# Softmax row sums from ScalarE's accumulators, and GpSimd's scaling of the probabilities moved ahead of the inverse deviations

## What was changed

The four exponentials of a unit also write their row sums (accum_out), and VectorE no longer reduces the probabilities; the reciprocal of the sums now follows directly behind the scaling of the heads, and one wait for VectorE's own reduction goes. GpSimd scales the probabilities of s-17 before it does the statistics of s-14, not after.

```diff
@@ exponent (ScalarE)
                 for h in range(4):
-                    r = e.activation(PR[:, n % 2, h, :], pscore[:, h * P:(h + 1) * P], ACT.Exp, bias=negmax[:, n % 2, h:h + 1])
+                    r = e.activation(PR[:, n % 2, h, :], pscore[:, h * P:(h + 1) * P], ACT.Exp, bias=negmax[:, n % 2, h:h + 1],
+                                     accum_out=rowsum[:, n % 2, h:h + 1])
                 r.then_inc(s_exp.sem, 1)
@@ VectorE
-            def sum_probs(e, n):
+            def invert_sums(e, n):
                 e.wait_ge(*s_exp(n + 1))
-                if n >= 2:
-                    e.wait_ge(*s_prob(n - 1))
-                dve_own.did(e.tensor_reduce(rowsum[:, n % 2, :], PR[:, n % 2, :, :], AXX, ALU.add))
-                return dve_own.all()
+                e.reciprocal(rowsum[:, n % 2, :], rowsum[:, n % 2, :]).then_inc(s_inv.sem, 1)
@@ vector
                     if 0 <= s - 15 < N:
                         norm(e, s - 15)
+                    if 0 <= s - 17 < N:
+                        invert_sums(e, s - 17)
...
-                    summed = sum_probs(e, s - 17) if 0 <= s - 17 < N else None
                     if out:
                         round_out(e, s - 19, 1)
-                    if summed:
-                        e.wait_ge(*summed)
-                        e.reciprocal(rowsum[:, (s - 17) % 2, :], rowsum[:, (s - 17) % 2, :]).then_inc(s_inv.sem, 1)
-                    if out:
                         round_out(e, s - 19, 2)
@@ gpsimd
                 for s in range(END):
                     n, r = s - 17, s % J
-                    if 0 <= s - 14 < N:
-                        statistics(e, s - 14)
                     if 0 <= n < N:
                         e.wait_ge(*s_inv(n + 1))
                         e.tensor_tensor(PR[:, n % 2, :, :], PR[:, n % 2, :, :], bc(rowsum[:, n % 2, :], 2, P),
                                         ALU.mult).then_inc(s_prob.sem, 1)
+                    if 0 <= s - 14 < N:
+                        statistics(e, s - 14)
```

## What the kernel has to compute

```python
ln_out = _ln(hidden_states, ln_w, ln_b)
q = _ln(_fp8_linear_pertensor(ln_out, wq, wq_scale, q_in_scale).reshape(b, s, g, hpg, d), qln_w, qln_b)
k = _ln(_fp8_linear_pertensor(ln_out, wk, wk_scale, k_in_scale).reshape(b, s, g, d), kln_w, kln_b)
v = _fp8_linear_pertensor(ln_out, wv, wv_scale, v_in_scale).reshape(b, s, g, d)
core = _gqa(q, k, v).reshape(b, s, nh * d)
...
xout = _gqa(qx, kx, vx).reshape(b, s, nh * d)
catq = _div_clamp_fp8(jnp.concatenate([core, xout], axis=-1), proj_smooth)
return jnp.einsum('bsi,oi->bso', catq, wproj) * (proj_in_scale * proj_w_scale)
# _gqa: scores = q k^T / sqrt(d); p = softmax(scores); out = p v
```

## The kernel as it stood

| | |
|---|---|
| time, median of 3 runs (lowest to highest) | 2311.08 us (2305.88 to 2316.23) |
| span of the profiled execution | 2310.3 us |
| TensorE busy over the span | 2128.1 us (92%) |
| VectorE | 1875.6 us (81%) |
| ScalarE | 1352.1 us (59%) |
| GpSimd | 1309.6 us (57%) |

### Its profile

How to read it: one execution, slowest core, us unless ns; L and a number is a source line. 1 busy time by engine, 2 the same in 40 slices (tenths; PEclk the granted TensorE clock), 3 DMA queues, 4 the chain that set the end, 5 groups by cost and what they waited for, 6 DMA issues and landing times. The chain is left out here.

```text
span 2310.3 us, 43817 instructions
## 1 busy us (share of the span) xinstructions
PE 2128.1 (92%) x14547; PEld 1779.1 (77%) x14554; DVE 1875.6 (81%) x3860; ACT 1352.1 (59%) x3406; POOL 1309.6 (57%) x1973
## 2 busy tenths in 40 slices
PE   5989999899999988999998899999899999669998
PEld 2368888789888877888887788888788888346666
DVE  5876677699999989999998677777687887687997
ACT  2223454688888877888886433333445455686775
POOL 4923344388999978999997211110244445555444
PEclk9999999999999999999999999999899999899999
DMA  4211021310000020000000400000100000002010
GB/s 136 85 40 73 37 91 51 112 51 15 15 17 15 20 87 15 19 17 15 19 8 1 129 26 21 22 28 1 67 8 9 6 8 1 1 1 72 29 36 20
DMA packets 39934, 82.41 MB, mean 36 GB/s; under 512 B 6048, under 2 KB 25824, under 8 KB 35776
## 3 DMA queue, kind: packets, MB, share of 16 engines
q1 hardware_dynamic: 39712, 79.60, 10.4%
HBM read 67.00 MB, written 12.58 MB: 34 GB/s over the span
## 5 line engine op out<-in xcount | busy, mean ns | idle before, releaser
L1619 PE MATMUL bank<-l_wr,l_xq 128*128 128x256 f32 (+1 forms) x1024 | 212.9, 350 | 2.2 <-ACT l_raw L1727 1.3
L1004 PE MATMUL bank<-m_xr,m_wgr 128*128 128x512 f32 x864 | 209.8, 391 | 0.4 <-DVE m_xr L1126 0.4
L1004 PEld LDWEIGHTS bank<-m_xr,m_wgr 128*128 128x128 f32 x864 | 157.6, 188 | 30.5 <-issue 0.7
L1945 POOL TENSOR_TENSOR l_tiny<-l_tiny,l_minus_half 128x6 f32<-128x6 f32 x128 | 174.7, 1365 | 10.7
L1741 ACT ACTIVATE xn_T<-bank,l_head_b,l_head_w 128x512 f32<-128x512 f32 x128 | 99.6, 778 | 127.9 <-PE bank L1667 127.9
L1619 PEld LDWEIGHTS bank<-l_wr,l_xq 128*128 128x128 f32 x1024 | 157.4, 190 | 19.5 <-issue 2.7
L922 POOL TENSOR_TENSOR m_wgr<-m_wg,m_wgr 128x512 fp32r<-128x512 f32 x18 | 23.3, 1292 | 260.3 <-ACT m_wgr L911 260.3
L1656 PE MATMUL bank<-l_wpr,l_cat 128*128 128x256 f32 x1024 | 166.9, 305 | 0.8 <-POOL l_cat L1995 0.8
L1634 PE MATMUL bank<-xn_T 128*128 128x128 f32 x1024 | 140.9, 281 | 19.6 <-ACT xn_T L1713 18.3
L1634 PEld LDWEIGHTS bank<-xn_T 128*128 128x128 f32 x1024 | 129.6, 193 | 33.1 <-issue 26.4
L1727 ACT COPY l_raw<-bank 128x512 f32<-128x512 f32 x256 | 140.2, 611 | 24.3 <-PE bank L1625 16.5
(11 more groups left out here) (403 smaller groups left out, 6407.6 us busy)
## 6 DMA issues: line engine op xcount, KB each, us to landing
l_stage<-in_l_w SPq DMA_DIRECT2D x8, 1024.0 KB, 4.8
l_xs<-l_saved SPq DMA_DIRECT2D x25, 256.0 KB, 2.7
l_centred<-l_stage SPq DMA_DIRECT2D x6, 1024.0 KB, 4.1
l_stage<-l_centred SPq DMA_DIRECT2D x6, 1024.0 KB, 4.9
m_unsplit<-in_m_w SPq DMA_DIRECT2D x14, 384.0 KB, 3.4
m_wg<-in_m_gu SPq DMA_DIRECT2D x18, 256.0 KB, 2.7
x_norm<-in_ctxT_b SPq DMA_DIRECT2D x32, 128.0 KB, 2.0
l_stage<-in_l_wp SPq DMA_DIRECT2D x4, 1024.0 KB, 4.8
```

What stands on the lines that cost most here:

```text
L1004: r = e.matmul(banks[2 * (n % 2) + half][:, :], WGR[:, u % 2, a, k, half, :], XR[:, b, k, cols], start=k == 0 and m == 0, stop=k == KT - 1 ...
L1619: r = e.matmul(to, XQ[:, q % 2, v, k, :], WR[:, j, part, k, h0 * P:h1 * P], start=k == 0 and part == 0, stop=k == KT - 1 and part == 1)
L1945: pool_own.did(e.tensor_tensor(r0, var, minus_half[:, :], ALU.pow))
```

## Expected

The prediction took the second layer's attention to be bound by a nearly full TensorE and its loop with ScalarE, almost without slack. Its terms: 2311 + 36 (accumulator reads) - 5 (vanished waits) = about 2342 us, range 2304 to 2362.

## Measured

Run time went up by 1.3%.

The changed kernel took 2339.65 us (median of four runs, 2339.25 to 2349.33) against 2308.48 us for the kernel before in the same comparison: a ratio of 1.0134, 95% interval 1.0115 to 1.0153, slower by 31.2 us. The profiled execution has a span of 2337.7 us against 2310.3.

The account below looks back on a forecast made before the run.

Parts of the forecast that it names:

- the loop of transposes, copy, exponentials and scores: Second layer's attention: TensorE transposes heads, ScalarE copies and does four exponentials, then TensorE writes scores; almost no slack.
- The price of a step: ScalarE's four exponentials with accumulators at 0.40 us instead of 0.285 each: 0.46 us more, about 0.36 after slack.
- slack of some 0.1 us: Second layer's attention: the 0.14 us from exponentials' end to scores' start, of which 0.1 us or so offsets the price.
- The count of the steps that pay: Some 100 of 128 attention steps pay; the 27 that waited for GpSimd already have room.
- The gain from GpSimd's new order: TensorE's 27 waits for scaled probabilities, 21.0 us together, go; 5 us of that is saved in time.
- its first term: 36 us added: some 100 of 128 attention steps each paying about 0.36 us for the accumulator reads.
- its second: 5 us subtracted: waits that vanish and are not eaten by the later exponentials.
- VectorE's saving: Second layer's attention: the reduction taken out of each step of VectorE is off the loop of TensorE and ScalarE.
- The rival: Accumulator reads hide while ScalarE waits for the heads, all 21 us of GpSimd waits saved: 2290 us; faster given 0.14.

## Afterwards

### Why the prediction was right, and which of its steps were off

**The main cause** is what the prediction named: in each of 128 steps ScalarE's four exponentials now take 1.50 us with their accumulator reads instead of 1.14 us, TensorE may write the next scores only behind them, and the loop of transposes, copy, exponentials and scores had next to no slack: in the stretch from 1000 to 1100 us none in every second step and 0.18 us in the others. There the mean step went from 6.13 to 6.41 us, the stage from the first of its heads' transposes to the last went from 816.9 to 844.6 us, and the kernel from 2308.48 to 2339.65 us (2342 was forecast). With the accumulators alone, written to a tile that nothing reads, the kernel took 2338.88 us against 2312.03 us before and had the same step of 6.41 us.

**That it's the place, and not ScalarE's load,** was shown with three small copies added to the kernel before: between the exponentials they made them 0.27 us longer and the kernel took 2328.90 us; in ScalarE's idle time, behind the squares, it took 2316.09 us, against 2312.49 us for the kernel before.

**The price of a step was too high, and its slack was read in the wrong place.** The prediction took the four exponentials with accumulators at 0.40 us each, from the third layer, where they read another source, and so 0.46 us more in a step; they measured 0.36 us more. It took the 0.14 us from the end of the exponentials to the scores for slack of some 0.1 us. The same 0.14 us stands in the changed kernel, whose scores wait for the exponentials, so it's the hand-over. The slack lay in every second step: steps of 6.05 and 6.2 us in turn all became 6.41 us, and so paid 0.36 and 0.18 us, 0.27 us on the mean and not 0.36. That the slack comes to 0.09 us on the mean, near the 0.1 us assumed, is luck.

**The count of the steps that pay was about right.** The prediction let 100 of 128 steps pay, since those that wait for GpSimd have room. In 22 steps in which TensorE waited 16 times for GpSimd, the accumulators with GpSimd's old order cost nothing (143.9 us against 143.8). The accumulators cost the kernel 25.7 us with that order, and 26.9 us where VectorE's reduction stayed too, where 36 us was forecast; 100 steps at 0.27 us are 27 us.

**The gain from GpSimd's new order, put at 5 us, did not come.** TensorE's waits for the scaled probabilities fell from 21.0 to 4.8 us, as expected, but with accumulators and the old order the ratio to the kernel before was 1.0107, with the new order 1.0134. The intervals (1.0082 to 1.0132, and 1.0115 to 1.0153) overlap, so the times leave open whether the new order costs anything. The traces point to a small cost: the 22 steps named took 143.9 us with the old order and 148.7 us with the new one, the stage 841.2 and 844.6 us. So the sum of 36 less 5 us met the measured 31.2 us because its first term was some 9 us too large and its second was a gain that is missing: the direction and the mechanism were right, the closeness of the number is luck.

**VectorE's saving was rightly said to lie off the loop.** With the accumulators and the old order, VectorE was busy for 1794.2 us against 1875.6 before, and the time (2337.68 us) was that of the accumulators with the reduction still there (2338.88 us).

**The rival** of the prediction, that the reads hide in the time in which ScalarE waits for the heads, had the right idle time and the wrong place: ScalarE still sat idle for 1.16 us in the step read, but ahead of the heads' copy, and the exponentials stand behind it. Moving the exponentials ahead of that copy brought the changed kernel to 2323.47 us; it then was held up by VectorE's maxima, for which the exponentials waited 117 times, 115.1 us in all.

**What the prediction didn't see:** that the new order on GpSimd costs little hangs on the accumulators. Without them, with VectorE still summing behind its scaling of the heads, the order alone cost 77 us (2388.80 us), by a loop of 6.94 us from the heads' scaling over the sums, the inverses, GpSimd's scaling and the statistics back to it.

### What to carry to other kernels

Before an operation is moved to an engine with idle time, look where that idle time stands: the same work was nearly free behind the squares and dear ahead of a signal for which TensorE waits. Count the slack of the loop, not the busy shares, and in several steps: the time from the last instruction ahead of the signal to the one that waits for it was 0.14 us where there was no slack at all, and 0.41 us in the step next to it. Of a change in two parts, test each by itself: an order that costs little beside a shorter chain can close a loop without it.

### What the runs showed of the hardware

An accumulator output shows in the trace as an instruction of its own, ACTIVATION_READ_ACCUMULATOR, behind each exponential, of 0.21 us on the mean here. It overlaps its neighbours: four exponentials of 128x128 from PSUM took 1.50 us with it and 1.14 us without.

VectorE lost 128 reductions of 0.68 us and was busier than before all the same. The timeline of the changed kernel shows one reason; behind it stands the group of the same instruction, first before, then after:

```profile
1031.40 1.04 POOL L1981 TENSOR_TENSOR xn_T<-xn_T,l_rowsum 128x512 f32<-128x512 f32 x1 [1.24 <-DVE l_rowsum L1867]
...
1031.55 1.03 DVE L1359 TENSOR_SCALAR l_eo<-l_eo 128x512 bf16<-128x512 bf16 x1
```

```profile
L1359 DVE TENSOR_SCALAR l_eo<-l_eo 128x512 bf16<-128x512 bf16 x128 | 37.7, 295 | 0.1
```

```profile
L1359 DVE TENSOR_SCALAR l_eo<-l_eo 128x512 bf16<-128x512 bf16 x128 | 109.7, 857 | 4.4
```

The rounding step of VectorE that took 0.295 us on the mean before takes 0.857 us: where it meets GpSimd's scaling it ends at 1032.58 us, just behind GpSimd's 1032.44. One step later it starts at 1039.03, behind GpSimd's scaling, and takes 0.29 us. That fits an instruction that stood still for most of its time where they met. The Trainium skill, page "SBUF — State Buffer", section "SBUF: two separate sides", says that VectorE in its two-port performance modes and GpSimd take a shared pair of memory ports for a whole instruction, and the later one is blocked. The trace agrees with it for this pair of instructions. Busy time of VectorE beside GpSimd is thus no measure of work; with the accumulators in place it grew by 110 us when nothing but GpSimd's order changed (1794.2 to 1903.9 us), while the steady step stayed the same (6.42 and 6.41 us).

The wait of the scores isn't always seen on TensorE itself. Its matmuls' ends are modelled, and in every second step read the matmul ahead covers the gap; then only the weight load of the scores shows idle time (90.5 us in all, against 54.0 us that the matmuls show).
